# Expert tiles whose up product keeps the weights on the array, regrouped first loads, layer 0 normalised on DVE, another stage order

### What is the reference?

```python
x = L0_attn_x                                   # (8, 256, 128) f32
xn = layernorm(x)
x = x + attn0(xn) + moe(xn)
xn = layernorm(x)
x = x + attn1(xn) + fp4_ffn(xn)

# attn0: 16 query heads of 8, 4 key/value heads; attn1: 16 heads of 8 with RoPE; both softmax over 256 keys
# moe: 8 experts, top 2 of each token
router_probs = softmax(x_flat @ gate_w)         # (2048, 8)
top_k_probs, top_k_idx = top_k(router_probs, 2); top_k_probs /= sum(top_k_probs)
gate_up = einsum("nd,edh->enh", x_flat, gate_up_w)          # h = 512: 256 gate, 256 up
hidden = silu(gate_out) * up_out
expert_out = einsum("enf,efd->end", hidden, down_w)
output = sum(chosen experts' rows * top_k_probs)
# fp4_ffn: gate, up and down products on operands quantised to FP4 in blocks of 16
```

### What was edited?

- `up`: each of the four 128-wide pieces of the expert's weights is the stationary operand, and the tile's 128 tokens move. Twelve matmuls of 128 columns replace three of 512. The output has the hidden features on the partitions.
- `ht` (two transposes on PE, a copy on ACT) is gone; `dn` reads `hid` as it is.
- The first loads fall into two groups with a semaphore each; the first group holds what `xt` and `qk` need. `x` part 2 is sent ahead of the stages.
- The wait for the zeroed rows of `q_d` stands in row 0's `sk`.
- The zeroing of `xs_d` is `load` 0, the expert weights are `load` 1, the rest follow as `load` 2 and 3.
- `la` of layer 0 runs on DVE; the addition of `bo` to x is a stage of its own (`xb`).
- `ORDER` is rearranged from start to end; its start is shown.

```diff
@@ -52,158 +52,154 @@
 
 
 ORDER = [
-    ("const", 0, 2), ("const", 0, 0), ("ln", 0, 0), ("const", 0, 4), ("la", 0, 0), ("xt", 0, 0), ("hl", 0, 0),
-    ("load", 0, 0), ("const", 0, 5), ("ln", 1, 0), ("qk", 0, 0), ("la", 1, 0), ("la", 2, 0), ("rt", 0, 0),
-    ("hl", 1, 0), ("sk", 0, 0), ("xt", 1, 0), ("const", 0, 1), ("xt", 2, 0), ("la", 3, 0), ("ln", 4, 0),
-    ("load", 0, 1), ("rt", 1, 0), ("rt", 2, 0), ("qk", 1, 0), ("qk", 2, 0), ("xt", 3, 0), ("s", 0, 0), ("hl", 2, 0),
-    ("s", 0, 1), ("hl", 3, 0), ("s", 0, 2), ("rt", 3, 0), ("s", 0, 3), ("s", 0, 4), ("s", 0, 5), ("s", 0, 6),
-    ("sk", 1, 0), ("la", 4, 0), ("hl", 4, 0), ("la", 5, 0), ("s", 0, 7), ("s", 0, 8), ("s", 0, 9), ("s", 0, 10),
-    ("s", 0, 11), ("s", 0, 12), ("s", 0, 13), ("s", 0, 14), ("s", 0, 15), ("s", 1, 0), ("xt", 4, 0), ("xt", 5, 0),
-    ("s", 1, 1), ("m", 0, 0), ("s", 1, 2), ("s", 1, 3), ("s", 1, 4), ("s", 1, 5), ("s", 1, 6), ("s", 1, 7),
-    ("s", 1, 8), ("sm", 0, 0), ("s", 1, 9), ("v", 0, 0), ("la", 6, 0), ("xt", 6, 0), ("s", 1, 10), ("s", 1, 11),
-    ("rt", 4, 0), ("st", 0, 0), ("st", 0, 1), ("load", 0, 2), ("st", 0, 2), ("hl", 5, 0), ("st", 0, 3), ("la", 7, 0),
-    ("load", 0, 3), ("rt", 5, 0), ("st", 0, 4), ("s", 1, 12), ("st", 0, 5), ("xt", 7, 0), ("s", 1, 13), ("s", 1, 14),
...
+    ("const", 0, 2), ("const", 0, 0), ("const", 0, 5), ("ln", 0, 0), ("la", 0, 0), ("const", 0, 3), ("hl", 0, 0),
+    ("const", 0, 4), ("xt", 0, 0), ("ln", 1, 0), ("qk", 0, 0), ("sk", 0, 0), ("rt", 0, 0), ("la", 1, 0), ("la", 2, 0),
+    ("hl", 1, 0), ("xt", 1, 0), ("xt", 2, 0), ("hl", 2, 0), ("xb", 0, 0), ("ln", 4, 0), ("rt", 1, 0), ("rt", 2, 0),
+    ("la", 3, 0), ("la", 4, 0), ("qk", 1, 0), ("qk", 2, 0), ("s", 0, 0), ("s", 0, 1), ("s", 0, 2), ("s", 0, 3),
+    ("const", 0, 1), ("xt", 3, 0), ("s", 0, 4), ("rt", 3, 0), ("hl", 3, 0), ("la", 5, 0), ("xt", 4, 0), ("s", 0, 5),
+    ("hl", 4, 0), ("s", 0, 6), ("la", 6, 0), ("s", 0, 7), ("sk", 1, 0), ("load", 0, 0), ("s", 0, 8), ("s", 0, 9),
+    ("s", 0, 10), ("s", 0, 11), ("load", 0, 1), ("s", 0, 12), ("s", 0, 13), ("v", 0, 0), ("s", 0, 14), ("s", 0, 15),
+    ("hl", 5, 0), ("hl", 6, 0), ("s", 1, 0), ("s", 1, 1), ("s", 1, 2), ("s", 1, 3), ("xt", 5, 0), ("la", 7, 0),
+    ("m", 0, 0), ("s", 1, 4), ("s", 1, 5), ("s", 1, 6), ("xt", 6, 0), ("sm", 0, 0), ("load", 0, 2), ("s", 1, 7),
+    ("s", 1, 8), ("s", 1, 9), ("s", 1, 10), ("s", 1, 11), ("xt", 7, 0), ("v", 1, 0), ("s", 1, 12), ("s", 1, 13),
+    ("st", 0, 0), ("st", 0, 1), ("s", 1, 14), ("rt", 4, 0), ("st", 0, 2), ("st", 0, 3), ("st", 0, 4), ("s", 1, 15),
+    ("st", 0, 5), ("st", 0, 6), ("rt", 5, 0), ("m", 1, 0), ("sm", 1, 0), ("split", 0, 0), ("st", 0, 7), ("rt", 6, 0),
+    ("st", 0, 8), ("pv", 0, 0), ("st", 0, 9), ("rt", 7, 0), ("st", 0, 10), ("st", 0, 11), ("st", 0, 12),
+    ("pick", 0, 0), ("st", 0, 13), ("pv", 0, 1), ("st", 0, 14), ("st", 0, 15), ("sk", 2, 0), ("pv", 0, 2),
+    ("st", 1, 0), ("st", 1, 1), ("st", 1, 2), ("cnt", 0, 0), ("st", 1, 3), ("st", 1, 4), ("st", 1, 5), ("st", 1, 6),
+    ("st", 1, 7), ("qk", 3, 0), ("qk", 4, 0), ("st", 1, 8), ("pv", 0, 3), ("ev", 0, 0), ("st", 1, 9), ("s", 2, 0),
+    ("st", 1, 10), ("st", 1, 11), ("load", 0, 3), ("s", 2, 1), ("st", 1, 12), ("st", 1, 13), ("ot", 0, 0),
+    ("s", 2, 2), ("s", 2, 3), ("st", 1, 14), ("s", 2, 4), ("st", 1, 15), ("s", 2, 5), ("s", 2, 6), ("pv", 1, 0),
...
 ]
 
 
@@ -217,7 +213,7 @@
 
 
 UNITS = {
-    "side": {"xt": 1, "rt": 1, "cnt": 1, "te": 1, "up": 1, "ht": 1, "dn": 1, "v": 1, "qk": 1, "q": 1,
+    "side": {"xt": 1, "rt": 1, "cnt": 1, "te": 1, "up": 1, "dn": 1, "v": 1, "qk": 1, "q": 1,
              "m": 1, "ot": 1, "at": 1, "wo": 1, "xqt": 1, "fg": 2, "hqt": 1, "fin": 1, "fp4t": 1},
     "ring": {"s": 1, "st": 1},
     "group": {"pv": 1},
@@ -372,7 +368,6 @@
         xe = [sb(f"xe{n}", [P, 2, P], F16) for n in range(2)]
         th = [sb(f"th{n}", [P, FF]) for n in range(2)]
         hid = [sb(f"hid{n}", [P, FF]) for n in range(2)]
-        hT = [sb(f"hT{n}", [P, FC, P]) for n in range(2)]
         ysb = [sb(f"ysb{n}", [P, YG, D]) for n in range(2)]
         xout = [t[:, 0:QT, :] for t in ysb]
         chosen = hid[0].rearrange("p (k t e) -> p k t e", k=TOPK, e=E)
@@ -419,14 +414,15 @@
         group_done = [sem(f"group_done{n}") for n in range(BANKS["group"])]
         pv_read = sem("pv_read")
         x_in = [sem(f"x_in{n}") for n in range(3)]
-        early_in, wgu_in, wdn_in, weights_in = sem("early_in"), sem("wgu_in"), sem("wdn_in"), sem("weights_in")
+        early_in, small_in, weights_in = sem("early_in"), sem("small_in"), sem("weights_in")
+        wgu_in, wdn_in = sem("wgu_in"), sem("wdn_in")
         ways_turned = sem("ways_turned")
         wgu_hi, wgu_split = sem("wgu_hi"), sem("wgu_split")
         fp4_weights = sem("fp4_weights")
         consts_set = [sem(f"consts_set{n}") for n in range(4)]
         plan_consts, plan_masks = sem("plan_consts"), sem("plan_masks")
         zeros_set, q_zeroed, xs_zeroed = sem("zeros_set"), sem("q_zeroed"), sem("xs_zeroed")
-        stats_set = sem("stats_set")
+        stats_set, rstd_set = sem("stats_set"), sem("rstd_set")
         xn_set = [sem(f"xn_set{l}") for l in range(2)]
         xhl_set, xb_set, x1_set = sem("xhl_set"), sem("xb_set"), sem("x1_set")
         both_set, gap_set, gap_exp, share_set = sem("both_set"), sem("gap_set"), sem("gap_exp"), sem("share_set")
@@ -452,8 +448,11 @@
         block = ctx.enter_context(nc.Block())
 
         early = [
-            (ident[:], a["ident"]), (cols[:], a["cols"]), (gate_w[:], a["gate_w"]), (iota8[:], a["iota8"]),
-            (wq[0][:], a["wq0"]), (wk[0][:], a["wk0"]), (wv[0][:], a["wv0"]), (bo[:], a["bo"].partition_broadcast(P)),
+            (ident[:], a["ident"]), (wq[0][:], a["wq0"]), (wk[0][:], a["wk0"]), (cols[:], a["cols"]),
+        ]
+        small = [
+            (gate_w[:], a["gate_w"]), (iota8[:], a["iota8"]), (wv[0][:], a["wv0"]),
+            (bo[:], a["bo"].partition_broadcast(P)),
         ]
         late = [
             (fraw[:, 0:2, 0, :], a["w_gate"][0:256, :].rearrange("(c p) d -> p c d", p=P)),
@@ -464,7 +463,7 @@
             (wks[:], a["wks"]), (wv[1][:], a["wv1"]), (wo[1][:], wo_d[1]), (ways_bv[:], bv_d),
             (ropec[:], a["ropec"]), (ropes[:], a["ropes"]),
         ]
-        EARLY_IN, LATE_IN = 16 * len(early), 16 * len(late)
+        EARLY_IN, SMALL_IN, LATE_IN = 16 * len(early), 16 * len(small), 16 * len(late)
         X_PARTS = [(0, 1), (1, 4), (4, ROWS)]
 
         def normed_with(j):
@@ -486,11 +485,13 @@
             for dst, src in early:
                 sp.dma_start(dst, src).then_inc(early_in, 16)
             load_x(1)
+            for dst, src in small:
+                sp.dma_start(dst, src).then_inc(small_in, 16)
+            load_x(2)
             sp.wait_ge(zeros_set, 1)
             for n in range(2):
                 sp.dma_start(q_d[n][:, K_ROWS:Q_ROWS, :], zrow[0:H, None, :].broadcast_to([H, 2, TOK])
                              ).then_inc(q_zeroed, 16)
-            sp.wait_ge(q_zeroed, 32)
 
             for step in ORDER:
                 name, j, n = step
@@ -498,10 +499,12 @@
                 if name == "load":
 
                     if n == 0:
-                        load_x(2)
+                        sp.dma_start(xs_d.rearrange("(t p) d -> p t d", p=P),
+                                     zrow[:, None, :].broadcast_to([P, TILES, 2 * D])).then_inc(xs_zeroed, 16)
+                    elif n == 1:
                         sp.dma_start(wgu.rearrange("p (e f) -> p e f", e=E), a["wgu"].rearrange("e d f -> d e f")
                                      ).then_inc(wgu_in, 16)
-                    elif n == 1:
+                    elif n == 2:
                         for w in range(2):
                             sp.dma_start(wo_d[w].rearrange("(a b d) n -> a b (d n)", b=2, d=HD),
                                          a[f"wo{w}"].rearrange("(b a d) n -> a b (d n)", b=2, d=HD)
@@ -509,13 +512,10 @@
                         sp.dma_start(bv_d.rearrange("(a b d) c -> a b (d c)", b=2, d=HD),
                                      a["cols"].rearrange("(b a d) c -> a b (d c)", b=2, d=HD)
                                      ).then_inc(ways_turned, 16)
-                    elif n == 2:
+                    elif n == 3:
                         sp.wait_ge(ways_turned, 48)
                         for dst, src in late:
                             sp.dma_start(dst, src).then_inc(weights_in, 16)
-                    elif n == 3:
-                        sp.dma_start(xs_d.rearrange("(t p) d -> p t d", p=P),
-                                     zrow[:, None, :].broadcast_to([P, TILES, 2 * D])).then_inc(xs_zeroed, 16)
                     else:
                         sp.dma_start(wdn[:].rearrange("p (e d) -> p e d", d=D),
                                      a["wdn"].rearrange("e (c p) d -> p (e c) d", p=P)).then_inc(wdn_in, 16)
@@ -538,6 +538,8 @@
                     sp.dma_start(kd.rearrange("h r n -> h (r n)"),
```

(77 more changed lines are left out.)

### What does the profiler show before the change?

The page is one execution under the profiler, slowest core; times in us unless marked ns, Lnnn a source line. Parts: engine busy times, 40 slices in busy tenths (PEclk is TensorE's granted clock), DMA queues, the critical chain, the costliest instruction groups (busy, mean ns, idle before and its releaser), DMA issues.

```text
span 475.1 us, 9378 instructions
## 1 busy us (share of the span) xinstructions
PE 389.9 (82%) x3127; PEld 242.0 (51%) x3127; DVE 338.6 (71%) x844; ACT 279.4 (59%) x637; POOL 201.1 (42%) x224
## 2 busy tenths in 40 slices
PE   2677767892898889988886787688989999899987
PEld 0344444451555555554533553454656567566655
DVE  5589728862688643374672468899889999899762
ACT  1304643592557576765343843776975958973893
POOL 7994017784000000000178688767475136540111
PEclk9999879997899999999977989999999999999999
DMA  3722823422621002110310033030211111211000
GB/s 73 258 79 78 251 64 107 146 78 89 175 75 37 18 19 74 34 34 19 90 47 26 2 90 92 4 90 4 85 57 36 42 39 27 82 34 50 3 26 23
DMA packets 46645, 31.58 MB, mean 66 GB/s; under 512 B 6248, under 2 KB 43880, under 8 KB 46600
## 3 DMA queue, kind: packets, MB, share of 16 engines
q1 hardware_dynamic: 44552, 26.79, 19.5%
q0 software_dynamic: 2048, 4.20, 3.0%
HBM read 17.31 MB, written 13.80 MB: 65 GB/s over the span
## 4 chain that ended last, share of the span: by engine, by line
PE 33%; DVE 23%; POOL 19%; issue 10%; ACT 8%; DMA 6%; SPq 1%; POOLq 0%; DVEq 0%; ACTq 0%
DVE nm L1237 12%; POOL xs_d L988 6%; PE pvb L725 6%; PE ring L710 4%; PE side L663 4%; ACT ex L892 3%; POOL ygat L1000 3%; PE ring L696 3%; PE side L650 3%; DMA m_d<-m 3%; POOL xn L966 2%; PE side L756 2%; PE side L657 2%; PE side L652 2%; PE side L651 2%
## 5 line engine op out<-in xcount | busy, mean ns | idle before, releaser
L1237 DVE TENSOR_REDUCE nm<-ring 128x2 f32<-128x512 f32 x256 | 159.3, 678 | 20.5 <-PE ring L696 20.4
L892 ACT ACTIVATE ex<-ring 128x512 f32<-128x512 f32 x256 | 137.8, 615 | 26.1 <-PE ring L710 25.4
L696 PE MATMUL ring<-kst,qst 128*128 128x256 f16 x512 | 90.3, 287 | 13.0 <-DVE nm L1237 8.5
L710 PE MATMUL ring<-qst,kst 128*128 128x256 f16 x512 | 84.6, 282 | 18.7 <-DMA qst<-m_d 7.2
L710 PEld LDWEIGHTS ring<-qst,kst 128*128 128x128 f16 x512 | 44.9, 101 | 49.5 <-ACT ex L892 12.8
L725 PE MATMUL pvb<-ex,vaug 128*32 128x256 f32 x1024 | 69.5, 398 | 0.5 <-ACT osb L896 0.3
L696 PEld LDWEIGHTS ring<-kst,qst 128*128 128x128 f16 x512 | 42.8, 101 | 51.2 <-DVE nm L1237 25.5
L988 POOL DMA_INDIRECT xs_d<-routed,slot x32 | 31.3, 978 | 36.7 <-DVE slot L1188 27.5
L725 PEld LDWEIGHTS pvb<-ex,vaug 128*32 128x32 f32 x1024 | 29.3, 112 | 27.4 <-issue 14.6
L1202 DVE SCALAR_TENSOR_TENSOR th<-th,side 128x256 f32<-128x256 f32 x39 | 16.4, 420 | 35.7 <-ACT th L831 34.8
L937 POOL TENSOR_TENSOR dq<-f,fam 128x352 f32<-128x352 bf16 x1 | 0.8, 786 | 88.2 <-DVE f L1090 88.2
(11 more groups left out here) (180 smaller groups left out, 704.7 us busy)
## 6 DMA issues: line engine op xcount, KB each, us to landing
qst<-q_d SPq DMA_DIRECT2D x64, 52.0 KB
q_d<-qk SPq DMA_DIRECT2D x16, 192.0 KB, 2.6
kst<-k_d SPq DMA_DIRECT2D x64, 48.0 KB
xs_d<-zrow SPq DMA_DIRECT2D x1, 2496.0 KB, 11.9
y_d<-ysb SPq DMA_DIRECT2D x13, 192.0 KB, 2.1
xst<-xs_d SPq DMA_DIRECT2D x3, 768.0 KB, 7.6
xst<-in_wgu_dram SPq DMA_DIRECT2D x1, 2048.0 KB, 9.5
k_d<-qk SPq DMA_DIRECT2D x8, 192.0 KB, 2.4
```

The source lines that it names most:

```text
L696: last = pe.matmul(ring[h][:, q, :], qst[p][:, n // GRP, q * P:(q + 1) * P], kst[p][:, n, :], start=True, stop=True)
L710: last = pe.matmul(ring[h][:, kt, :], kst[p][:, n, kt * P:(kt + 1) * P], qst[p][:, n // GRP, :], start=True, stop=True)
L892: act.activation(ex[:, g, n % GRP, :, :], ring[h][:], ACT.Exp, scale=SCALE[l]).then_inc(ring_read[h], 1)
L1237: dve.tensor_reduce(nm[p][:, n % GRP, n // GRP, :], ring[h][:], AX_X, ALU.max, negate=True).then_inc(ring_read[h], 1)
```

### What were the times without the change?

| what | value |
|---|---|
| median of 3 runs | 477.78 us (476.69 to 478.64) |
| profiled execution, its own time and its span | 477.05 us, 475.1 us |
| PE, DVE, ACT, POOL busy in the span | 389.9, 338.6, 279.4, 201.1 us |
| PE busy in 0 to 40, 40 to 60, 60 to 80, 80 to 100, 100 to 120 us | 24.04, 14.34, 16.03, 16.14, 10.80 us |
| PE busy in 120 to 230 us, in which most tiles run | 98.15 us |
| PE, DVE busy in 300 to 450 us | 135.27, 138.56 us |
| store of q to DRAM (192 KB), median from issue to landing | 2.6 us |
| one f16 weight load of 128x128 (L710), mean | 101 ns |

### What did the forecast say?

Before the tiles it took transfers and POOL as the bound, from 120 us PE, in layer 1 PE and DVE. 12 (start) + 4 (tiles) + 3 (latency, smaller stalls) = 19 us gave 459 us, range 447 to 472.

### Did it help?

The kernel needs nearly the same time, 0.43% less.

The changed kernel takes 475.55 us (median of 15 runs, 472.72 to 479.4), the kernel before 477.42 us in the same comparison (476.14 to 478.64). The ratio is 0.9957, 95% interval 0.9939 to 0.9976: 2 us faster, where 19 were predicted. The profiled execution of the changed kernel is its slowest of the 15: 479.4 us, span 477.6 us.

A forecast was written before the change was run, and what follows sets the result against it.

The forecast's parts named there:

- The up product: Per tile, transposes and a copy go: 0.1 us less, 4 us for 39; latency and smaller stalls perhaps 3 us.
- The start: Before the tiles: tiles can start 15 us earlier, counted as 12 because more attention work is put before them.
- The stalls that the prediction named: Before the tiles: row 0's q store, 6.2 us against median 2.6; second store of maxima, 10.37 us against 2.56.
- their pause: Scatters on POOL: the pause beginning at 100.51 us goes, some 3 us with the work around it.
- The rival that was named: In the up product: twelve register-addressed weight loads can't run ahead; 23 us in the open, 482 us; chance 0.08.
- Layer 1: Layer 1, bound by PE and DVE, both over 90% busy: same work, given no gain.
- All the rest: Everything outside the up product: the 12 us from the tiles starting earlier, with layer 1 given nothing.

### Why was the prediction wrong?

The prediction was 459 us (447 to 472), with chances of 0.88 for faster and 0.04 for within half a per cent. The time is 475.55 us against 477.42, faster by 0.43% and outside the range: it is the outcome that had 0.04. Two steps failed, and the first is the main cause.

**The up product, predicted to save 7 us (0.1 us of PE per tile and some latency), costs 7.5 us.** Put alone into the old kernel it takes it from 478.4 to 485.9 us. The step added up columns: twelve 128-column matmuls at half of the 0.13 us that a pair with fixed addresses takes, against three of 512. It left out that each distinct address made from the expert number costs PE's sequencer a register instruction of 46 ns, and that cutting the weights into four stationary pieces makes eight such addresses per tile of what had been two. With the up weights at fixed addresses (one expert's weights for all tiles) the same product takes 464.2 us in the old order, and the old product 473.1. So the register work costs 21.7 us with the new product against 5.1 with the old, 16.6 us more, about 0.07 us for each register instruction. The product's own saving is 8.9 us, close to the 7 predicted: the saving was real, and a cost larger than it was missing from the sum. In the changed kernel itself fixed addresses give 453.8 us instead of 475.6.

**The start, predicted to bring the tiles 12 us forward, did not: the first scatter began at 69.30 us against 68.99, and the first tile's transpose at 121.5 against 118.1.** The stalls that the prediction named did shrink. Row 0's q comes back 2.9 us after its store and not 6.2, the store of row 1's maxima takes 2.5 us and not 10.4, and the scatters lost their pause. What was not followed is where the moved transfers went. The zeroing (2.5 MB) and the expert weights (2.0 MB) were issued at 30.8 and 31.3 us, and row 0's maxima, issued at 39.55 us on the same queue, came back only at 48.71, 9.2 us instead of 2.6. PE waited up to 7.8 us for them, and row 1's maxima came back at 60.25 us, hardly earlier than the 60.85 of before. The 3.6 us by which q came back earlier (17.07 us against 20.65) were lost ahead of that already: row 0's maxima were sent at 39.55 us, before at 37.84. With only these two transfers kept apart from the maxima, the first scatter began at 63.3 us and the kernel took 469.1 us instead of 475.6. The stall had been moved, not removed. The Trainium skill, in DMA: Bandwidth & Descriptors, section Queues, rings and completion order, states that descriptors of one ring are consumed in ring order. By that rule a small store behind 4.5 MB waits for them, and this trace agrees: the expert weights, 17.2 us from issue to landing, had landed at 48.5 us and the maxima were back at 48.7, 9.2 us after their issue, against 2.0 us without the two in front.

**The rival that was named, 482 us at a chance of 0.08, came nearer than the forecast, by another cause.** It said that weight loads with addresses from a register can't run ahead and lie in the open. The loads are hidden: with fixed addresses, matmuls with a weight load each start 0.055 to 0.06 us apart, and with addresses from the register those inside a piece start 0.06 to 0.07 us apart. What lies in the open is the address arithmetic ahead of a piece. That the number came near is luck.

**Layer 1, predicted to give nothing,** gave about 3 us. From the first gather to the end the four kernels with the old order took 237.9 to 240.2 us, the four with the new order 234.9 to 236.7, whatever their up product. Which change of place does it was not taken apart.

The balance: the up product was forecast to gain 7 us and lost 7.5, which is 14.5 of the 16.5 us by which the forecast missed. All the rest was forecast at 12 us and is worth 9 to 10, 2 to 3 less, by the difference between the old kernel with the new product alone (485.9 us) and the changed kernel (475.6), and as much with fixed addresses (464.2 and 453.8). So that sum came out near, but not on the path that was forecast. The scatters did not begin earlier. Instead PE no longer stands still for 8.5 us ahead of the first tile, as the new order has attention work there, and the part behind the tiles is shorter; how much each is worth was not measured alone. The 6.5 us of the stalled maxima come on top of what the change gave.

### What carries over to other kernels?

When an operand's address comes from a register, count the distinct addresses per iteration before counting columns: look for the register instructions at the matmul's line in the trace, and compare the distances between matmul starts. Of the 21.7 us that the register work cost in the changed kernel only 6.7 stood in waits on issue; 14.5 stood in the distances between overlapping matmuls, where neither busy time nor waits show them. When a large transfer is moved out of the way of one small round trip, follow it to its new place and look which small round trip stands behind it there. Change the operand layout and the address of the operand in separate runs; here one gained 9 us and the other lost 17.

### What did the runs show of the hardware that was not expected?

- A register instruction of PE's sequencer takes 46 ns by itself and 0.066 to 0.070 us of the kernel's time each (5.1 us for 78, 21.7 us for 312), in a stage where PE is over 85% busy. Two of them go with each group of three matmuls, and the groups start 0.093 us further apart than without them. In one tile of 39 PE had about 2 us of other matmuls to work off first; there the same matmuls with register addresses followed 0.055 to 0.06 us apart and the instructions cost nothing to be seen.
- Matmuls of 128 f16 columns, each with its own 128x128 weight load, start 0.055 to 0.06 us apart at a granted clock of 1.00 (2.4 GHz) when the addresses are fixed. The Trainium skill, in TensorE: Matmul & The Clock Gate, section Wait — 56ns, not 53.3ns?, gives 55.6 ns for back-to-back 128-column matmuls; the trace agrees. The same page, section Back-to-back issue gap, gives about 81 ns for a sustained stream of load and matmul pairs at 128 columns; here twelve such pairs took 0.055 to 0.06 us each, and the measurement decides.
- The issue of the expert weights alone held the SP queue for 7.04 us when it stood behind the zeroing, and 0.44 us when the zeroing had been issued 23 us before it and it stood behind the maxima.
